# Row products in three pairs of PSUM banks, one accumulator bank, and an earlier y load

**Profiler page.** One profiled execution on the slowest core, in us unless ns is written; L12 is line 12 of the kernel. 1 busy time (PEld: TensorE's weight loads), 2 busy tenths in 40 slices (PEclk: granted clock), 3 DMA queues, 4 the chain that ended last, 5 costly groups with the idle time before them and its releaser, 6 DMA issues.

```text
span 989.1 us, 24497 instructions
## 1 busy us (share of the span) xinstructions
PE 798.1 (81%) x9542; PEld 475.4 (48%) x9542; DVE 722.4 (73%) x998; ACT 571.1 (58%) x757; POOL 406.7 (41%) x452
## 2 busy tenths in 40 slices
PE   3979889225969934898898898898898898898895
PEld 3534458213449922454554554454454454454453
DVE  4687734106937683889889889889889889889885
ACT  3201334002143344778778778778778778778773
POOL 6200001000010035665665665665675675576530
PEclk9998898757989976999999999999999999999999
DMA  5000040241005486577577688577688687678650
GB/s 217 12 0 1 0 86 22 28 87 14 1 1 159 114 241 198 159 211 228 170 204 237 169 210 229 170 204 233 172 207 226 177 204 232 174 200 231 178 151 12
DMA packets 96882, 142.70 MB, mean 144 GB/s; under 512 B 42672, under 2 KB 80912, under 8 KB 92256
## 3 DMA queue, kind: packets, MB, share of 16 engines
q1 hardware_dynamic: 84096, 114.43, 42.2%
q0 software_dynamic: 12448, 25.35, 9.4%
q10 hardware_dynamic: 288, 2.21, 0.6%
HBM read 108.90 MB, written 14.68 MB: 125 GB/s over the span
## 4 chain that ended last, share of the span: by engine, by line
PE 61%; DVE 20%; DMA 6%; issue 5%; SPq 3%; ACT 2%; DVEq 1%; ACTq 0%
PE PS L1027 58%; DVE regW L966 5%; DVE X L763 4%; DVE regH L918 4%; DVE regL L966 3%; PE PS L1251 2%; PE PS L1150 1%; DMA X<-in_x 1%; DVE X L766 1%; DVE stats L767 1%; SPq L341 1%; ACT PAD L516 1%; DMA mix_swap<-regU 1%; DMA regW<-y_swap 1%; DMA u_swap<-regU 1%
## 5 line engine op out<-in xcount | busy, mean ns | idle before, releaser
L465 POOL DMA_INDIRECT regW<-patch_table,regW x384 | 370.6, 965 | 132.5 <-issue 107.3
L1027 PE MATMUL PS<-regL 64*128 64x384 f32 x1152 | 238.9, 521 | 40.8 <-DMA regW<-taps 16.7
L966 DVE SCALAR_TENSOR_TENSOR regW<-regW,PS 128x768 f32<-128x768 f32 x192 | 178.6, 951 | 59.3 <-PE PS L1027 59.0
L966 DVE SCALAR_TENSOR_TENSOR regL<-regL,PS 128x768 f32<-128x768 f32 x192 | 177.2, 951 | 46.7 <-PE PS L1027 45.1
L650 ACT ACTIVATE regL<-regW,spc 128x768 f32<-128x768 f32 x192 | 169.8, 926 | 48.3 <-DMA regW<-positions 32.8
L650 ACT ACTIVATE regW<-regW,spc 128x768 f32<-128x768 f32 x192 | 172.5, 925 | 29.5 <-DMA regW<-positions 20.5
L1027 PEld LDWEIGHTS PS<-regL 64*128 64x128 f32 x1152 | 93.5, 186 | 126.9 <-DVE regW L966 43.1
L1027 PE MATMUL PS<-PAD,taps 128*128 128x512 f32 x224 | 105.1, 628 | 13.3 <-ACT PAD L516 12.6
L1027 PE MATMUL PS<-regL,regW 64*128 64x384 f32 x384 | 79.2, 517 | 43.3 <-DVE regW L966 21.6
L1027 PE MATMUL PS<-regL,spc 128*32 128x128 f32 x2560 | 110.4, 277 | 0.4 <-DVE regL L966 0.4
L1027 PEld LDWEIGHTS PS<-regL,spc 128*32 128x32 f32 x2560 | 80.4, 109 | 52.4 <-issue 51.8
(11 more groups left out here) (120 smaller groups left out, 816.3 us busy)
## 6 DMA issues: line engine op xcount, KB each, us to landing
regW<-positions SPq DMA_DIRECT2D x32, 1536.0 KB, 7.1
regL<-positions SPq DMA_DIRECT2D x64, 288.0 KB
patch_table<-regL SPq DMA_DIRECT2D x35, 256.0 KB, 3.1
regW<-patch_table,regW POOLq DMA_INDIRECT x384
regL<-positions SPq DMA_DIRECT2D x64, 96.0 KB
regW<-taps SPq DMA_DIRECT2D x64, 88.0 KB
regL<-taps SPq DMA_DIRECT2D x32, 160.0 KB
regL<-taps SPq DMA_DIRECT2D x32, 144.0 KB
```

Of the source, the lines that this page charges most:

```text
L465: eng.indirect_dma_start(G[:, u, q * 128:(q + 1) * 128], None, table_d, bass.IndirectOffsetOnAxis(ap=slot[:, u, q:q + 1], axis=0)).then_in ...
L966: eng.scalar_tensor_tensor(out=e, in0=e, scalar=1.0, in1=PS[:, 2 * v:2 * v + 2, 0:GN], op0=ALU.min, op1=ALU.mult).then_inc(z_ready, 1)
L1027: return eng.matmul(out, lhsT, rhs, start=start, stop=stop)
```

**Starting point.**

| | before |
|---|---|
| time, median of 3 | 989.45 us |
| the profiled execution's own time | 990.92 us |
| span in its profile | 989.1 us |
| PE busy | 798.1 us (81%) |
| DVE busy | 722.4 us (73%) |
| ACT busy | 571.1 us (58%) |
| POOL busy | 406.7 us (41%) |
| chain that ended last | PE 61%, DVE 20%, DMA 6%, issue 5% |
| its largest line | PE PS L1027, 58% |

**Task.**

```python
    x = x + _L0_conv_ref(_gn(x), L0_conv_kernel)
    x = x + _L1_conv_ref(_gn(x), L1_conv_kernel)
    x = x + _L2_conv_ref(_gn(x), ...)
    x = x + _L3_conv_ref(_gn(x), ...)
# and in _L3_conv_ref, with dsc the normalized depthwise and pointwise convolution of its input:
        offset = conv2d(dsc, off_w, off_b)
        dc = deform_conv(dsc, offset, dc_w, dc_b)      # 9 taps, each bilinear at its own y and x
        nhwc = dc.transpose(0, 2, 3, 1)
        m = nhwc.mean(-1, keepdims=True)
        v = nhwc.var(-1, keepdims=True)
        ln = (nhwc - m) * jax.lax.rsqrt(v + EPS) * ln_g + ln_b
        attn = jax.nn.sigmoid(ln.transpose(0, 3, 1, 2))
        return dsc * attn
```

**Modification.** Four things change together. The row products rotate through three pairs of banks (0 to 5) in place of two, so `rows` runs three steps ahead and not two. The two accumulator banks (4 and 5) become one, bank 6, and a tile's first projection waits until the accumulator of the tile before is copied. The turned gathered sums move from bank 6 to bank 7, which they share with the centring and the variance, and the short operations of both engines move to other steps. SyncE loads y first, as soon as ScalarE has used the buffer, and then, once the row products are done, the row blocks and x.

```diff
             def load(t, u):
-                eng.wait_ge(rows_done, (t - 1) * NS)
-                load_x(t, u)
-                load_rows(t, u)
                 eng.wait_ge(e_ready, (t - 1) * NS)
                 load_y(t, u)
+                eng.wait_ge(rows_done, (t - 1) * NS)
+                load_rows(t, u)
+                load_x(t, u)
...
-                     PS[:, 4 + u, 0:256].rearrange("p (r n) -> p r n", r=2)).then_inc(acc_copied, 1)
+                     PS[:, 6, 0:256].rearrange("p (r n) -> p r n", r=2)).then_inc(acc_copied, 1)
...
-                copy(Sth, PS[:, 6, 0:GBLK * 128]).then_inc(sth_copied, 1)
+                copy(Sth, PS[:, 7, 0:GBLK * 128]).then_inc(sth_copied, 1)
...
                     y_step(t, u, s, first)
-                    if s == 0 and not first:
+                    if s == 3 and not first:
                         copy_turned(t - 1, pair == 0)
-                    if s == 0 and u == 0 and pair == 2:
+                    if s == 4 and u == 0 and pair == 2:
                         gate_log(i - 2)
-                    if s == 1 and u == 1 and pair:
-                        square(i - 1)
-                    if s == 2 and u == 0 and pair == 2:
+                    if s == 6 and u == 0 and pair == 2:
                         gate_value(i - 2)
                     if s == 5 and u == 1 and pair:
-                        log_variance(i - 1)
-                    if s == 6 and u == 1 and pair:
-                        inverse_deviation(i - 1)
-                    if s == 8 and not first:
+                        square(i - 1)
+                    if s == 7 and not first:
                         if u == 1 and pair:
                             eng.wait_ge(cen_done, i)
                         copy_acc(t - 1, 1 - u)
@@ -683,8 +679,12 @@
                         x_distances(t + 1, 1 - u, i + 1 + u)
                     if s == 9 and not last:
                         x_hats(t + 1, 1 - u)
-                    if s == 11 and u == 1 and pair:
-                        gate_exponent(i - 1)
+                    if s == 9 and u == 1 and pair:
+                        log_variance(i - 1)
+                    if s == 10 and u == 1 and pair:
+                        inverse_deviation(i - 1)
+                    if s == 1 and u == 0 and pair == 2:
+                        gate_exponent(i - 2)
...
-                    v = s % 2
+                    v = s % 3
...
-                    if u == 1 and pair and s == 4:
+                    if u == 1 and pair and s == 7:
                         normed(i - 1)
...
-                    ins = mm(PS[:, 2 * (s % 2) + h, 0:GN], weights, points)
+                    ins = mm(PS[:, 2 * (s % 3) + h, 0:GN], weights, points)
...
-            def center(p, first=False):
+            def center(p, copied):
+
+                eng.wait_ge(acc_copied, 2 * p + 2)
+                eng.wait_ge(sth_copied, copied)
+                mm(PS[:, 7, 0:256], k("c1"), A[:, 0:256], True, False)
+                mm(PS[:, 7, 0:256], k("c2"), A[:, 256:512], False, True).then_inc(cen_done, 1)
...
-                        if s + 2 < NS:
-                            rows(t, u, s + 2, i + 1)
+                        if s + 3 < NS:
+                            rows(t, u, s + 3, i + 1)
                         elif not last:
-                            rows(t + 1, 1 - u, s + 2 - NS, i + 1 + u)
-                    if lo == 0 and pair:
-                        eng.wait_ge(acc_copied, t - 1)
+                            rows(t + 1, 1 - u, s + 3 - NS, i + 1 + u)
+                    if lo == 0 and (pair or u):
+                        eng.wait_ge(acc_copied, t)
                     for s in range(lo, lo + BLK):
                         project(t, u, s)
                     if lo + BLK == 8:
+                        if u == 1 and pair:
+                            eng.wait_ge(y_ready, i)
                         turn_gathered(t, u, pair == 0 and u == 0)
-                        if u == 0 and pair:
-                            center(i - 1, pair == 1)
+                    if lo + BLK == 4 and u == 1 and pair:
+                        variance(i - 1)
+                    if lo + BLK == 10 and u == 0 and pair:
+                        center(i - 1, t + 1)
                 project_gathered(t, u)
-                if u == 0 and pair:
-                    variance(i - 1)
```

More of the change, by code:

```diff
@@ L701, in _ @@
                 mixed_tile(PAIRS - 1, 1, last=True)
+                copy_turned(T - 1)
+                gate_exponent(PAIRS - 2)
                 gate_log(PAIRS - 2)
                 gate_value(PAIRS - 2)
-                copy_turned(T - 1)
                 copy_acc(T - 1, 1)
@@ L1011, in _ @@
                 eng.wait_ge(p_copied_a, NT)
-                eng.memset(PS[:, 4:6, 0:256], 0.0).then_inc(acc_zeroed, 1)
+                eng.wait_ge(pos_copied, PB)
+                eng.memset(PS[:, 6, 0:256], 0.0).then_inc(acc_zeroed, 1)
                 for t in range(2):
@@ L1197, in gathered_tile @@
                 for n in range(5):
-                    mm(PS[0:64, 4 + u, 0:128], w("dc", n * P, n * P + 64), St[:, n * 128:(n + 1) * 128], n == 0, n == 4)
+                    mm(PS[0:64, 6, 0:128], w("dc", n * P, n * P + 64), St[:, n * 128:(n + 1) * 128], n == 0, n == 4)
                 for n in range(4, 9):
-                    ins = mm(PS[64:128, 4 + u, 128:256], w("dc", n * P + 64, (n + 1) * P), St[:, n * 128:(n + 1) * 128], n == 4, n == 8)
+                    ins = mm(PS[64:128, 6, 128:256], w("dc", n * P + 64, (n + 1) * P), St[:, n * 128:(n + 1) * 128], n == 4, n == 8)
                 ins.then_inc(acc_done, 1)
@@ L1232, in project @@
                             at = C * (2 * part + b)
-                            ins = mm(PS[at:at + C, 4 + u, 0:128], dn("dcr", tap * C, (tap + 1) * C),
+                            ins = mm(PS[at:at + C, 6, 0:128], dn("dcr", tap * C, (tap + 1) * C),
                                      hat_of(u, s)[:, b, kx * 128:(kx + 1) * 128], s == 0 and kx < 2, s == NS - WJ - 1 and kx > 0)
@@ L1240, in project @@
                         at = C * (n % 3)
-                        ins = mm(PS[at:at + C, 4 + u, 128:256], dn("dcr", tap * C, (tap + 1) * C),
+                        ins = mm(PS[at:at + C, 6, 128:256], dn("dcr", tap * C, (tap + 1) * C),
                                  hat_of(u, s)[:, h, kx * 128:(kx + 1) * 128], j == 0 and n < 3, j == WJ - 1 and n in (3, 4))
@@ L1250, in turn_gathered @@
                 for n in range(GBLK):
-                    ins = eng.transpose(PS[:, 6, n * 128:(n + 1) * 128], Smh[:, u, n * 128:(n + 1) * 128], ident)
+                    ins = eng.transpose(PS[:, 7, n * 128:(n + 1) * 128], Smh[:, u, n * 128:(n + 1) * 128], ident)
                 ins.then_inc(turned, 1)
@@ L1255, in project_gathered, with center_all @@
                 eng.wait_ge(sth_copied, t + 1)
-                mm(PS[64:96, 4 + u, 128:256], dn("dcg", 0, C), Sth[:, 0:128], False, True)
+                mm(PS[64:96, 6, 128:256], dn("dcg", 0, C), Sth[:, 0:128], False, True)
                 for n in range(GBLK):
-                    ins = mm(PS[96:128, 4 + u, 128:256], dn("dcg", n * 64 + C, (n + 1) * 64), Sth[:, n * 128:(n + 1) * 128],
+                    ins = mm(PS[96:128, 6, 128:256], dn("dcg", n * 64 + C, (n + 1) * 64), Sth[:, n * 128:(n + 1) * 128],
                              n == 0, n == GBLK - 1)
                 ins.then_inc(acc_done, 1)
-            def center(p, first=False):
+            def center(p, copied):
[3 more added lines that the diff above has]
+                mm(PS[:, 7, 0:256], k("c2"), A[:, 256:512], False, True).then_inc(cen_done, 1)
+            def center_all(p, first=False):
                 eng.wait_ge(acc_copied, 2 * p + 2)
@@ L1287, in mixed_tile @@
                     if lo + BLK == 8:
+                        if u == 1 and pair:
+                            eng.wait_ge(y_ready, i)
                         turn_gathered(t, u, pair == 0 and u == 0)
-                        if u == 0 and pair:
-                            center(i - 1, pair == 1)
+                    if lo + BLK == 4 and u == 1 and pair:
+                        variance(i - 1)
+                    if lo + BLK == 10 and u == 0 and pair:
+                        center(i - 1, t + 1)
                 project_gathered(t, u)
-                if u == 0 and pair:
-                    variance(i - 1)
             with eng.If(eng.value_load(near_flag[0:1, 0:1], min_val=0, max_val=1) > 0):
-                rows(0, 0, 0, 1)
-                rows(0, 0, 1, 1)
+                for s in range(3):
+                    rows(0, 0, s, 1)
                 for i in (0, 1):
@@ L1305, in _ @@
                 mixed_tile(PAIRS - 1, 1, last=True)
-                center(PAIRS - 1)
+                center(PAIRS - 1, T)
                 variance(PAIRS - 1)
@@ L1310, in _ @@
                 gathered_tile(0, 0)
+                eng.wait_ge(acc_copied, 1)
                 gathered_tile(1, 1)
-                center(0, True)
```

(5 more changed lines are left out.)

**Forecast.** No engine was taken as full; a loop of 35 us over two tiles through x's load, ScalarE and TensorE gives 17.6 us a tile against 18.5. About 0.8 us in each of 29 tiles, 23 us: 966 us, 8 in 10 between 936 and 991.

**Effect.** The kernel now needs 6.4% more time.

| | before | after |
|---|---|---|
| time, median | 989.53 us | 1053.61 us (1051.89 to 1054.66, 4 runs) |
| ratio to before | | 1.0643, 95% interval 1.0624 to 1.0663 |
| span of the profiled execution | 989.1 us | 1051.1 us |
| PE busy | 798.1 us | 825.6 us |
| DVE busy | 722.4 us | 722.0 us |

The change made the kernel 6.4% slower. VectorE and ScalarE do the same work in the same time; the 2.0 us a tile are waits, and 32 tiles of them are 63 us, near the 62 us between the two spans. The last row is worked out from the starts of the sixth and the twenty-sixth x load in each trace: 493.62 and 865.21 us before, 508.45 and 919.51 us after.

What follows compares the result with a forecast made beforehand.

Steps and rivals of the forecast that it cites:

- loop over two tiles: x at 11 us, ScalarE about 16 us until the accumulator copy, some 8 us of products: 35 us, 17.6 a tile against 18.5.
- The third pair of banks frees VectorE from waiting for TensorE: Row products on two bank pairs start late; a third removes most of VectorE's 2.7 us a tile wait, about 0.8 won.
- The wait for y goes with the earlier load: First y hat on ScalarE waits about 1 us a tile for its load; y leaving before the others removes that.
- x lands about 11 us after the row products: Row blocks go ahead of x in the loads; x estimated 11 us after the previous tile's row products, distances before at 7.3.
- The other side, x 3 us later and 1003 us: x 3 us late, ScalarE's copies late, both banks' waits hold TensorE: 19 us a tile, 1003 us; slower by over 0.2%: 0.17.

**Why the prediction was wrong.**

The prediction was 966 us, within 936 to 991, for a kernel that takes 1053.6. The main cause of the loss is the new load order. The x positions are loaded last, behind the row blocks and y's 1536 KB: they land 13 to 14.5 us after the tile's loads are released, where they landed in 7.3, and ScalarE has to wait for them in every tile (86.6 us in a stretch of 500). With the old load order and all the rest of the change the kernel takes 959.9 us; with the new load order alone, on the old banks, 1039.3. With all of the change but y moved behind x it takes 1003.0 us. So of the 88 us between forecast and measurement, 51 are y's place ahead of x, which the prediction put at nothing, and 37 are its loop over two tiles, which it sized too small.

**The third pair of banks frees VectorE from waiting for TensorE: the direction was right.** The prediction gave 0.8 us a tile, 23 us in all, and that with x landing late. With the load order put back the change takes 959.9 us, 30 us under its kernel before (ratio 0.97), and a tile takes 17.64 us in place of 18.58. VectorE's waits for TensorE on the tiles of one stretch of 450 us fell from 65.8 to 45.5 us. The moved short operations and the one accumulator bank are in this kernel too, and how much is the third pair's own was not tested. In the kernel as it was changed nothing of this is left: VectorE waits 74.2 us for TensorE in a stretch of 500, where it waited 73.4 before.

**The wait for y goes with the earlier load: right, and of no use.** ScalarE's waits for y are gone from the list after. They were more than the 1 us a tile that the prediction read, which is the line of one of the two hat buffers; the other line before is

```profile
ACT regW L650 <- DMA regW<-positions: 16.7, 14, 1.8
```

and the two together are 44.8 us, 1.7 us a tile. But y's place in the order was taken by x, which ScalarE needs for two passes of 1.58 and 1.47 us, with y hats between and behind them.

**x lands about 11 us after the row products: this is the step that failed.** It held only for a kernel in which y goes out last: there x landed 11.1 us after. In the change it is 13.0 us from that point in one tile, and in the next, where ScalarE's last y hat releases the loads and not the row products, 14.1 us from the first row block load. The prediction said that y now leaves before the others, and put nothing down for its bytes ahead of x. y's buffer comes free with ScalarE's last y hat, and ScalarE was made late by x, so y went out 0.5 to 1.5 us ahead of the row blocks, and its 1536 KB were in the DMA engines ahead of x. With y cut to 64 KB, all waits and issues kept, the kernel takes 1004.2 us, so y's bytes there are 49 of the loss. With y's wait kept at the head but the load put behind x it takes 1005.5: the wait itself costs little, the bytes behind it do.

The last x load, from its issue to where ScalarE goes on, where it is on the chain of waits between 500 and 900 us, took 4.1 to 4.9 us with y behind it and 4.3 to 5.2 with a y of 64 KB ahead; in the change, with y issued about 8.6 us earlier, it took 5.2 to 7.2 us, and with x ahead of most row blocks and y only 3.3 to 4.5 us earlier 7.3 to 8.7. The Trainium skill's page "DMA: Bandwidth & Descriptors", under "Queues, rings and completion order", says that an engine's hardware DMAs stand in one ring on each DMA engine and are consumed in ring order. This case's traces agree: in the kernel that loads row blocks, x and y in this order the full y was issued 0.66 us behind the last x load, and that load still landed in 4.06 us.

**A loop of 35 us over two tiles, 17.6 a tile: it was not the loop that set the period, and it was sized too small.** Two loops were there.
- With y first, the one that binds goes through SyncE and closes in one tile: x landed, ScalarE 5.5 us to its last y hat of the tile, then 8.7 us of issues (0.6 for y, 5.9 for the row blocks, 2.2 for x up to its last issue), then 6.1 us until x lands. That is 20.3 us. In every second tile the row products release the row blocks about 1 us later than this, and it is 20.8; the measured period is 20.55. With a transfer of 4.25 us, as with the small y, I estimate this loop at 18.4 us, under the 18.96 of the other, and then it no longer sets the period.
- With y last, it is the prediction's loop, x at 11.1 us as said, but it took 18.96 us a tile and 1003 us, where 17.6 and 966 were forecast. The prediction had TensorE held at the accumulator's copy, 16 us after x, with 8 us of products to follow. The trace shows it held at the copy of the turned sums, 9.1 us after x landed, because the centring shares the bank of these sums and stands ahead of the next row products; from there it was 16.5 us until these products released the next loads. The loop is 36.7 us in one pair of tiles and 37.9 in the mean. Whether an earlier copy of the turned sums would win this back wasn't tried.

That 17.6 us a tile was measured after all, with the old load order (17.64), is luck: the load that closes the two-tile loop there is y, which lands 7.0 us after its issue at the end of the queue, and not x. The prediction's own sum was also loose: half of 35 is 17.5, and 1.0 us in each of 29 tiles would have been 29 us and 960.

**The other side, x 3 us later and 1003 us: the mechanism was named, its price was not.** x was 2 to 3 us later than estimated, with the copies and the banks' waits as said. But the load loop closed at 20.5 us and not 19, and the time is 50 us over that scenario. The kernel with y last took just this time, 1003.0 us, but by chance: x was not late there. The two parts of the load order add more than their sum on the new banks: x behind the row blocks costs 43 us (959.9 to 1003.0), y ahead costs 26.5 with x still ahead of six of the seven row block loads (986.4), and both cost 93.7.

**What to carry to other kernels.**

When loads share one queue, order them by when their consumer needs them, and count the bytes and the issues ahead of each: a load that is moved first pushes every other one back by its own transfer, here up to 4 us (8.04 against 4.06), and seven small loads cost 5.2 to 5.9 us of issues. Before moving a load ahead, find what releases it; if that is the engine which also waits for the load behind it, the two make a loop whose length is a floor for the period. And test the parts of a change that do different things apart: here the banks and their schedule won 30 us by themselves, and the load order hid it.

**What the runs showed of the hardware.**

TensorE's clock fell after a wait. In the kernel after, TensorE did nothing for 3.4 us while it waited for ScalarE's copy of the turned sums, and then (columns: stretch, length, PE, PEld, DVE, ACT and POOL busy with their counts, granted clock, DMA share, GB/s):

```profile
728.30:731.60 3.30, 0.00 (x0) 0.00 (x0) 1.55 (x2) 3.30 (x6) 2.38 (x4) 1.00 0.66 210
731.60:734.00 2.40, 2.31 (x6) 1.49 (x8) 0.00 (x0) 1.90 (x4) 1.79 (x3) 0.53 0.92 357
734.00:736.00 2.00, 2.00 (x11) 0.85 (x12) 0.58 (x1) 0.25 (x1) 1.64 (x2) 0.71 1.01 281
736.00:740.00 4.00, 4.00 (x66) 2.73 (x65) 3.73 (x5) 2.51 (x4) 1.89 (x2) 1.00 1.08 253
```

The granted clock was 0.53 and 0.71 in the two stretches behind the wait, near 1.2 GHz at first, and full again by 736. The two matmul groups there lasted 2.06 and 2.27 us; with row blocks, x and y in this order, where TensorE had been idle for 2.03 us and not 3.4, the clock stayed at 1.00 and the same groups lasted 1.13 and 1.56 us. So this wait cost about 1.6 us more than itself, and this is part of VectorE's 5.57 us behind it:

```profile
731.69 2.06 PE L1029 MATMUL PS<-regH,cst 128*128 128x256 f32 x4 [3.41 <-ACT regL L509]
...
733.67 2.27 PE L1029 MATMUL PS<-regL 64*128 64x384 f32 x8
...
735.42 0.95 DVE L967 SCALAR_TENSOR_TENSOR regL<-regL,PS 128x768 f32<-128x768 f32 x1 [5.57 <-PE PS L1029]
```

Also, how long an issue holds SyncE's queue did not follow the bytes it moves: mostly 0.5 to 0.7 us for row blocks of 8 KB and of 160 KB (one took 1.20), and 0.34 us for y's 1536 KB.
